# The logits' maxima over the partitions: one GpSimd instruction in place of transposes, diagonal tiles and products with ones

## The chip, the cores and the metric

One Trainium2 chip, all 8 NeuronCores. Each core runs the same program on its own batch row; nothing passes between the cores. The metric is the device time in microseconds of the slowest core, as a median of runs. Engines: PE (TensorE; PEld are its weight loads), ACT (ScalarE), DVE (VectorE), POOL (GpSimd), SP (SyncE, which issues most transfers).

## The reference

The input x has 8 rows of 512 tokens with 128 channels. It is normalised (layer norm) to xn, and the output is x + attention(xn) + soft mixture of experts(xn). The part that the change touches is the mixture's `combine`:

```python
logits = jnp.einsum('bmd,dnp->bmnp', x, phi)        # 512 tokens x 2048 slots a row
dispatch = jax.nn.softmax(logits, axis=0)           # over the 8 rows
combine = jax.nn.softmax(logits.reshape(bsz, m, n * p), axis=-1).reshape(bsz, m, n, p)
slots = jnp.einsum('bmd,bmnp->bnpd', x, dispatch)
y = jnp.einsum('bnpd,nde->bnpe', slots, W) + b[None, :, None, :]
out = jnp.einsum('bnpd,bmnp->bmd', y, combine)
```

`combine` is a softmax over all 64 x 32 = 2048 slots of a token, so each token's largest logit is taken off before the exponential.

## The kernel before

A core holds its own row's logits as `LT`, 128 partitions x 16 blocks x 512 tokens: the slots lie on the partitions, the tokens along the free dimension. A token's maximum therefore runs over 16 blocks and over 128 partitions.

Every engine works through an order written out by hand: `PE_TEXT`, `ACT_TEXT`, `DVE_TEXT`, `POOL_TEXT`, lists of steps with a name and a number. Engines meet by semaphores only. The steps that matter here:

- L0 to L7: own logits. PE multiplies, ACT copies into `LT` (`keep_logits`). max1 to max7 on DVE keep the running maximum of pairs of blocks in `top` (L798); after the last, L801 takes the maximum of `top`'s two halves.
- D0 to D55: differences of the logits to the 7 other rows, for the softmax over the rows. PE: six matmuls of 128x512 (L268 to L270) into a ring slot. ACT: exponential into `E` (L546), a ring of four buffers. DVE: addition to `acc` (L729 for the first of a chain, L733 for the others).
- A0 to A31: attention scores. PE L355 into a ring slot, two of them side by side; ACT exponential L539 into `probs`; PE multiplies with the values, pv0 to pv15 (L369).
- disp, low, slots, y: dispatch weights (ACT L554, L558, L559; DVE L779), slot inputs (PE L388 to L390, DVE copy L784), experts (PE L401, DVE L791).
- sub0 to sub3: DVE takes the maximum off four blocks of `LT` (L819); comb0 to comb3: ACT exponential of them (L587); C0 to C7: PE's combination (L447), into the output.

L, D and A share a PSUM ring of three slots, so a step k on PE waits until ACT has read step k - 3. All other results of PE pass through one bank, in PE's order: a step that writes it waits until the one before has been read.

The maximum over the partitions is made in two bank steps. maxT: PE turns `top` over in four transposes (L409), DVE reduces along the free dimension to `row_max` (L806) and multiplies the identity by it, four diagonal tiles (L810). maxB: PE multiplies a matrix of ones by the diagonal tiles (L417), which puts each token's maximum on all partitions, and DVE copies that to `top` (L814) for sub0 to sub3. PE's order around them:

```python
... pv9 D38 D39 D40 maxT D41 D42 pv10 pv11 A24
A25 maxB D43 A26 A27 slots1 D44 D45 D46 y1 pv12 A28 A29 D47 ...
```

DVE's order there is D35 D36 D37 maxT D38 D39 low3 D40 maxB sub0 D41 D42 D43 slots1 sub1, and ACT's is D38 D39 disp3 D40 D41 D42 A24 A25 yT2 D43 A26 A27 disp4. D42 on DVE opens a new `acc` buffer and waits for PE's slots1. POOL makes constants at the start and the inverse deviations of the eight rows (stats0 to stats7, L897 and L899) and two remainders of phi (L904); it has no step after stats7.

Of the kernel before, what the change touches and what calls it, by code (L numbers as in the profile page):

```python
# [7 lines left out]
F16 = mybir.dt.float16  # L8
# [8 lines left out]
P = 128  # L17
# [42 lines left out]
def diff_at(c, j, tp):  # L60
# [12 lines left out]
    xT0 L0 L1 qkv0 qkv1 qkv2 qkv3 L2 xT1 L3 L4 L5 L6 D0 stackT0 stackT1 L7 stackT2 D1 xT2 A0 A1 xT3 stackT3 A2  # L73
    D2 D3 D4 pv0 A3 A4 xT4 D5 pv1 A5 A6 xT5 D6 D7 pv2 A7 A8 xT6 D8 D9 A9 A10 pv3 xT7 D10 D11 D12 D13 D14 D15 A11
    D16 D17 pv4 D18 Y0 D19 D20 pv5 A12 A13 D21 D22 D23 D24 pv6 D25 D26 D27 A14 A15 slots0 D28 D29 D30 D31 pv7
    A16 A17 D32 D33 D34 D35 A18 A19 y0 pv8 A20 A21 Y1 D36 D37 A22 A23 pv9 D38 D39 D40 maxT D41 D42 pv10 pv11 A24
    A25 maxB D43 A26 A27 slots1 D44 D45 D46 y1 pv12 A28 A29 D47 pv13 A30 A31 Y2 D48 D49 pv14 pv15 D50 D51 D52 Y3
    D53 slots2 D54 D55 y2 C0 C1 AOT C2 proj C3 slots3 C4 y3 C5 C6 C7
"""
ACT_TEXT = """  # L80
# [9 lines left out]
    norm3 diff3 stats4 xT2 stats5 norm4 xT3 stats6 diff4 D0 norm5 D1 diff5 stats7 xT4 norm6 D2 diff6 D3 xT5 D4  # L90
    D5 norm7 diff7 xT6 D6 D7 xT7 D8 D9 D10 D11 D12 D13 D14 max1 D15 max2 D16 D17 D18 D19 D20 max3 own D21 vnorm
    Y0 low0 low1 D22 D23 D24 max4 D25 max5 D26 D27 D28 max6 D29 D30 D31 D32 slots0 low2 y0 Y1 D33 D34 max7 D35
    D36 D37 maxT D38 D39 low3 D40 maxB sub0 D41 D42 D43 slots1 sub1 D44 low4 y1 D45 D46 sub2 D47 low5 Y2 D48 D49
    Y3 D50 fin slots2 D51 D52 y2 D53 D54 D55 AOT low6 proj low7 sub3 slots3 y3 out
"""
POOL_TEXT = """
    stats0 phi2 stats1 phi3 stats2 stats3 stats4 stats5 stats6 stats7
"""

# [10 lines left out]
PE_PLAN, ACT_PLAN, DVE_PLAN, POOL_PLAN = parsed(PE_TEXT), parsed(ACT_TEXT), parsed(DVE_TEXT), parsed(POOL_TEXT)  # L111
RING = {s: k for k, s in enumerate(s for s in PE_PLAN if s[0] in ("L", "A", "D"))}

BANK_NAMES = ("xT", "qkv", "stackT", "Y", "slots", "y", "maxT", "maxB", "AOT", "proj")
BANK_WORK = [s for s in PE_PLAN if s[0] in BANK_NAMES]
BANKS = {s: k for k, s in enumerate(BANK_WORK)}
ON_SCALAR = ("qkv", "stackT")
# [13 lines left out]
def program(nc, x_own, x_rest, wq_t, wp_t, phi, W, b, out):  # L131
    ctx = ExitStack()
    with ctx:
        def sb(name, shape, dt=F32):
            return ctx.enter_context(nc.sbuf_tensor(name, shape, dt))

        def sem(name):
            return ctx.enter_context(nc.semaphore(name))
# [9 lines left out]
        qkv = nc.alloc_sbuf_tensor_at("qkv", [P, TT, 3 * C], F32, offset=at_disp)  # L148
        at_acc, acc = next_place(), sb("acc", [P, 2, TT, CW])
        disp_l = nc.alloc_sbuf_tensor_at("disp_l", [P, 2, TT, CW], F32R, offset=at_acc)  # L150
        ident, ident16, ones = sb("ident", [P, P]), sb("ident16", [P, P], F16), sb("ones", [P, P])
        x = sb("x", [P, TT, C])
        xn = sb("xn", [P, TT, C])
        dx = sb("dx", [P, 2, TT, C])
# [18 lines left out]
        Y = sb("Y", [P, TT, H, VC])  # L173
        vv, dots, inv_den = sb("vv", [P, TT * H]), sb("dots", [P, TT * H]), sb("inv_den", [P, TT * H])
        top = sb("top", [P, 2, NT])
        row_max = sb("row_max", [P, TT])
        inv_Z = sb("inv_Z", [P, TT])

        AO = work[:, 0]
        AOT = dx[:, 0].rearrange("p t c -> p (t c)")  # L180
        diag = top[:, 1].rearrange("p (t m) -> p t m", t=TT)
        max_all = top[:, 0]
        xn_h, xn_l = xn_split[:, 0], xn_split[:, 1]
        wq_raw = work[:].rearrange("p a t c -> p (a t c)")[:, 0:3 * C]
        phi_raw = acc[:, 1].rearrange("p t s -> p (t s)")
# [24 lines left out]
        bank_read, stats_out, aggr_out, norm_out = sem("bank_read"), sem("stats_out"), sem("aggr_out"), sem("norm_out")  # L210
        eps_out = sem("eps_out")
        wq_out, rms_out, split_out = sem("wq_out"), sem("rms_out"), sem("split_out")
        sum_out, top_out, rmax_out, diag_out = sem("sum_out"), sem("top_out"), sem("rmax_out"), sem("diag_out")
        vv_out, fin_out, invZ_out, total_out = sem("vv_out"), sem("fin_out"), sem("invZ_out"), sem("total_out")

        ident_out, consts, rstd_out, dx_out = sem("ident_out"), sem("consts"), sem("rstd_out"), sem("dx_out")
# [48 lines left out]
        def _(pe):  # L265
# [12 lines left out]
            def bank_slot(step):  # L278
                k = BANKS[step]
                if bank_before(k):  # L280
                    read_done(pe, bank_before(k))
                return bank_at(k)[:]
# [119 lines left out]
                                                slots_sb[:, e * NP:(e + 1) * NP], W_sb[:, c % W_RING, e, :], start=True, stop=True)  # L402
                last.then_inc(bank_filled, 1)

            def maxima_T(step):
                dst = bank_slot(step)
                pe.wait_ge(top_out, N_L)
                for t in range(TT):
                    last = nc.tensor.transpose(dst[:, t * P:(t + 1) * P], top[:, 0, t * P:(t + 1) * P], ident[:])  # L409
                last.then_inc(bank_filled, 1)  # L410

            def maxima_to_all(step):
                dst = bank_slot(step)
                pe.wait_ge(consts, 3)
                pe.wait_ge(diag_out, TT)
                for t in range(TT):
                    last = nc.tensor.matmul(dst[:, t * P:(t + 1) * P], ones[:], diag[:, t, :], start=True, stop=True)  # L417
                last.then_inc(bank_filled, 1)

            def attention_T(step):  # L420
                dst = bank_slot(step)
                pe.wait_ge(fin_out, 7)
# [12 lines left out]
            def combine(i):  # L435
                c, half = divmod(i, 2)
                pe.wait_ge(weights_out, c + 1)
                read_done(pe, ("y", c))
                if i == 0:
                    pe.wait_ge(consts, 4)  # L440
                    pe.wait_ge(yT_out, NHG)
                    pe.wait_ge(ring_read, len(RING) - 1)
                first = c * SUB + half * SUB // 2

                order = [(u, t) for u in range(first, first + SUB // 2) for t in range(TT)]
                for u, t in order if i < 2 * CH - 1 else sorted(order, key=lambda x: x[1]):
                    last = nc.tensor.matmul(comb_out(t), LT[:, u, t * P:(t + 1) * P], y[:, u, :], start=u == 0, stop=u == ST - 1)  # L447
                    if u == ST - 1:
                        last.then_inc(comb_done, 1)
# [5 lines left out]
            for step in PE_PLAN:  # L455
                name, n = step
                if name == "xT":
                    tokens_T(step)
                if name == "qkv":
                    qkv_products(step)  # L460
                if name == "L":
                    own_logits(step)
                if name == "D":
                    differences(step)
                if name == "stackT":
                    stack_T(step)
                if name == "A":
                    scores(step)
                if name == "pv":
                    weighted_values(n)  # L470
                if name == "Y":
                    heads_back(step)
                if name == "slots":
                    slots(step)
                if name == "y":
                    experts(step)
                if name == "maxT":
                    maxima_T(step)
                if name == "maxB":
                    maxima_to_all(step)  # L480
                if name == "AOT":
                    attention_T(step)
                if name == "proj":
                    project(step)
                if name == "C":
                    combine(n)

        @block.scalar
        def _(act):
# [25 lines left out]

            def values():
                read_done(act, ("qkv", TT - 1))
                act.wait_ge(consts, 5)
                copy(V_v, V_in).then_inc(V_out, 1)

            def stack_copy(step):
# [102 lines left out]
        def _(dve):  # L624
            def bank_full(step):
                k = BANKS[step]
                dve.wait_ge(bank_filled, k + 1)
                return bank_at(k)[:]
# [171 lines left out]
                    dve.wait_ge(top_out, u)  # L800
                    nc.vector.tensor_tensor(top[:, 0], top[:, 0], top[:, 1], ALU.max).then_inc(top_out, 1)  # L801

            def row_maxima(step):

                src = bank_full(step)
                nc.vector.tensor_reduce(row_max[:], src.rearrange("p (t s) -> p t s", t=TT), axis=AX.X, op=ALU.max).then_inc(bank_read, 1)  # L806
                read_done(dve, step)
                dve.wait_ge(ident_out, 2)
                for t in range(TT):
                    nc.vector.tensor_scalar(diag[:, t, :], ident[:], row_max[:, t:t + 1], None, ALU.mult).then_inc(diag_out, 1)  # L810

            def maxima_copy(step):
                src = bank_full(step)
                nc.vector.tensor_copy(max_all, src).then_inc(bank_read, 1)  # L814

            def subtract_max(c):
                read_done(dve, ("maxB", 0))
                part = LT[:, c * SUB:(c + 1) * SUB, :]
                nc.vector.tensor_tensor(part, part, max_all.unsqueeze(1).to_broadcast([P, SUB, NT]), ALU.subtract).then_inc(shift_out, 1)  # L819

# [19 lines left out]
            for step in DVE_PLAN:  # L840
# [38 lines left out]
                    add_bias(step)  # L879
                if name == "max":  # L880
                    running_max(n)
                if name == "maxT":
                    row_maxima(step)
                if name == "maxB":
                    maxima_copy(step)
                if name == "AOT":
                    attention_copy(step)
                if name == "proj":
# [5 lines left out]
        def _(gp):  # L894
# [6 lines left out]
            def phi_low(c):  # L901
                gp.wait_ge(phih_out, c + 1)
                s = slice(c * CW, (c + 1) * CW)
                nc.gpsimd.tensor_tensor(phi_l[:, s], phi_raw[:, s], phi_h[:, s].bitcast(F32), ALU.subtract).then_inc(phil_out[c], 1)  # L904

            def identity(t, done, at):
                nc.gpsimd.memset(t[:], 0.0).then_inc(done, 1)
                gp.wait_ge(done, at)
                nc.gpsimd.affine_select(out=t[:], in_=t[:], compare_op=ALU.not_equal, fill=1.0, base=0,
                                        pattern=[[-1, P]], channel_multiplier=1).then_inc(done, 1)  # L910
# [2 lines left out]
            nc.gpsimd.memset(minus_half[:], -0.5).then_inc(ident_out, 1)  # L913
            nc.gpsimd.memset(eps[:], LN_EPS).then_inc(ident_out, 1)
            identity(ident16, consts, 1)
            nc.gpsimd.memset(ones[:], 1.0).then_inc(consts, 1)
            nc.gpsimd.memset(y[:, :, C:CZ], 1.0).then_inc(consts, 1)
            nc.gpsimd.memset(V1[:], 1.0).then_inc(consts, 1)
            gp.wait_ge(ident_out, 4)
            for name, n in POOL_PLAN:  # L920
                if name == "stats":
                    inverse_std(n)
                if name == "phi":
                    phi_low(n)

# [22 lines left out]
```

## Time and profile before

| what | value |
|---|---|
| device time, median of 3 runs | 175.29 us (175.23 to 175.44) |
| profiled execution, slowest core, first to last instruction | 176.5 us |
| the same, all cores | 173.4 to 176.5 us |
| PE busy | 166.2 us, 94% |
| ACT busy | 139.5 us, 79% |
| DVE busy | 142.4 us, 81% |
| POOL busy | 14.8 us, 8%, all in the first 46 us |

The profile is of one execution, on its slowest core. A row of the time line gives the start in us from the span's start, the time busy, the engine, the line of the kernel, the operation, the tile written and those read, sizes, and in brackets how long the engine had been idle and whose end let it go on. Rows with x2 or more are neighbours merged into one, from the first start to the last end.

### The profile page before, as it was taken

Reading aid. Unit: us, or ns where it says so; the run is one execution under the profiler, and the core shown is the slowest. Engines: PE = TensorE matmul, PEld = TensorE weight load, DVE = VectorE, ACT = ScalarE, POOL = GpSimd, SP = SyncE. Lnnn points to the kernel's source line nnn. Section 1 sums busy time; section 2 is a strip of 40 time slices with the busy share of each in tenths; the row PEclk is TensorE's granted clock in tenths of the full one; section 3 lists DMA queues with packets and bytes.
Section 4 is the critical chain, followed back from the end, with each engine's and each line's share of the span. In section 5 each row is a group of like instructions: output and inputs, shape, how many; then the busy total and the mean of one; then the engine's idle time right before and its main releaser. Section 6 shows DMA issues by size and latency. Waiting matters only on the chain.

```text
span 176.5 us, 2854 instructions; the slowest of 8 cores (173.4 to 176.5 us)
## 1 busy us (share of the span) xinstructions
PE 166.2 (94%) x1020; PEld 122.2 (69%) x1020; DVE 142.4 (81%) x242; ACT 139.5 (79%) x154; POOL 14.8 (8%) x31
## 2 busy tenths in 40 slices
PE   6619999989999999999999999999999999999994
PEld 6407888765555876676785855866865588899893
DVE  2538399999998999599999759789899859997414
ACT  2313598999999979999998988999979995799400
POOL 4242700054200000000000000000000000000000
PEclk9985898999999989999999999999999999998999
DMA  5999800000003900000000006000006000000002
GB/s 163 159 345 173 151 21 4 0 0 0 0 6 126 340 9 0 6 0 0 0 0 0 4 0 238 0 4 2 0 4 238 0 0 0 4 2 4 0 0 59
DMA packets 5293, 9.09 MB, mean 51 GB/s; under 512 B 416, under 2 KB 3232, under 8 KB 4768
## 3 DMA queue, kind: packets, MB, share of 16 engines
q1 hardware_dynamic: 5136, 8.72, 18.0%
q10 hardware_dynamic: 144, 0.20, 0.3%
q8 instruction: 8, 0.13, 0.3%
q14 instruction: 5, 0.04, 0.1%
HBM read 8.65 MB, written 0.26 MB: 51 GB/s over the span
## 4 chain that ended last, share of the span: by engine, by line
PE 89%; DMA 5%; DVE 2%; ACT 1%; SPq 1%; issue 1%
PE ring L268 16%; PE ring L270 15%; PE ring L269 15%; PE pvb L369 9%; PE ring L447 6%; DMA W_sb<-x_rest 5%; PE ring L355 3%; PE ring L319 3%; PE ring L321 3%; PE bank L388 2%; PE ring L317 2%; PE pvb L447 2%; PE bank L401 2%; PE bank L389 2%; PE bank L390 2%; PE bank L295 1%
## 5 line engine op out<-in xcount | busy, mean ns | idle before, releaser
L546 ACT ACTIVATE E<-ring 128x1024 f32<-128x1024 f32 x56 | 55.8, 1031 | 7.2 <-PE ring L270 6.1
L733 DVE SCALAR_TENSOR_TENSOR acc<-E,acc 128x1024 f32<-128x1024 f32 x48 | 58.0, 1220 | 3.8 <-ACT E L546 3.2
L268 PE MATMUL ring<-phi_h,xT_h 128*128 128x512 f32 x112 | 46.3, 413 | 0.1
L270 PE MATMUL ring<-phi_h,xT_l 128*128 128x512 f32 x112 | 44.4, 396 | 0.0
L269 PE MATMUL ring<-phi_l,xT_h 128*128 128x512 f32 x112 | 44.3, 395 | 0.0
L539 ACT ACTIVATE probs<-ring 128x1024 f32<-128x1024 f32 x32 | 31.5, 1034 | 2.5 <-PE ring L355 2.1
L268 PEld LDWEIGHTS ring<-phi_h,xT_h 128*128 128x128 f32 x112 | 21.4, 191 | 8.9 <-issue 3.3
L270 PEld LDWEIGHTS ring<-phi_h,xT_l 128*128 128x128 f32 x112 | 21.4, 191 | 4.7
L269 PEld LDWEIGHTS ring<-phi_l,xT_h 128*128 128x128 f32 x112 | 21.4, 191 | 3.7
L369 PE MATMUL pvb<-probs,V 128*32 128x512 f32 x128 | 16.8, 608 | 0.0
L447 PE MATMUL ring<-y,LT 128*128 128x129 f32 x96 | 13.7, 283 | 0.0
L491 ACT ACTIVATE LT<-ring 128x1024 f32<-128x1024 f32 x8 | 8.1, 1023 | 6.3 <-PE ring L321 6.1
L447 PEld LDWEIGHTS ring<-y,LT 128*128 128x128 f32 x96 | 12.5, 199 | 0.0
L779 DVE TENSOR_TENSOR disp_l<-acc,disp_h 128x1024 fp32r<-128x1024 f32 x8 | 9.8, 1219 | 1.2 <-ACT acc L559 1.2
L319 PE MATMUL ring<-xT_l,phi_h 128*128 128x512 f32 x16 | 7.4, 465 | 3.0 <-DVE xT_l L664 3.0
L819 DVE TENSOR_TENSOR LT<-LT,top 128x2048 f32<-128x2048 f32 x4 | 9.1, 2285 | 0.0
L317 PE MATMUL ring<-xT_h,phi_h 128*128 128x512 f32 x16 | 7.3, 459 | 1.9 <-ACT xT_h L491 1.9
L587 ACT ACTIVATE LT<-LT 128x2048 f32<-128x2048 f32 x4 | 7.6, 1906 | 1.7 <-DVE LT L819 1.7
L634 DVE BATCH_NORM_STATS2 stats<-W_sb 128x6 f32<-128x128 f32 x28 | 6.0, 277 | 3.4 <-DMA W_sb<-x_rest 3.4
L355 PEld LDWEIGHTS ring<-stackT 32*128 32x128 f16 x64 | 1.7, 91 | 10.2 <-ACT E L546 6.2
L558 ACT ACTIVATE disp_h<-acc 128x1024 fp32r<-128x1024 f32 x8 | 8.5, 1061 | 0.3
L899 POOL TENSOR_TENSOR rstd<-rstd,minus_half 128x4 f32<-128x4 f32 x8 | 8.4, 1051 | 0.6
(125 smaller groups left out, 228.0 us busy)
## 6 DMA issues: line engine op xcount, KB each, us to landing
W_sb<-W SPq DMA_DIRECT2D x4, 1024.0 KB, 6.3
W_sb<-x_rest SPq DMA_DIRECT2D x7, 256.0 KB, 11.4
acc<-phi SPq DMA_DIRECT2D x4, 256.0 KB, 5.5
y<-b SPq DMA_DIRECT2D x4, 256.0 KB, 9.7
x<-x_own SPq DMA_DIRECT2D x1, 256.0 KB, 2.7
out<-x SPq DMA_DIRECT2D x4, 64.0 KB, 1.6
work<-wq_t ACTq DMA_DIRECT2D x1, 192.0 KB, 9.5
wp<-wp_t SPq DMA_DIRECT2D x1, 64.0 KB, 11.3
```

Source lines behind the costliest of these rows:

```text
L268: nc.tensor.matmul(dst, st_h, mv_h, start=True, stop=False)
L269: nc.tensor.matmul(dst, st_h, mv_l, start=False, stop=False)
L270: return nc.tensor.matmul(dst, st_l, mv_h, start=False, stop=True)
L317: nc.tensor.matmul(dst[:, n, :], phi_h[:, s], xT_h[:, 0, :], start=True, stop=False)
L319: nc.tensor.matmul(dst[:, n, :], phi_h[:, s], xT_l[:, 0, :], start=False, stop=False)
L369: last = nc.tensor.matmul(pvb[PAD * j:PAD * (j + 1), :], V1[:, kt, at:at + PAD], probs[:, probs_at(2 * u + j // 2), (j % 2) * NT:(j % 2 + ...
L447: last = nc.tensor.matmul(comb_out(t), LT[:, u, t * P:(t + 1) * P], y[:, u, :], start=u == 0, stop=u == ST - 1)
L539: nc.scalar.activation(probs[:, probs_at(a), :], src, ACT.Exp, scale=SCALE).then_inc(ring_read, 1)
L546: nc.scalar.activation(E[:, d % E_RING, :], src, ACT.Exp).then_inc(ring_read, 1)
L733: nc.vector.scalar_tensor_tensor(out=dst, in0=E[:, d % E_RING, :], scalar=MOST, in1=dst, op0=ALU.min, op1=ALU.add).then_inc(sum_out, 1)
L779: nc.vector.tensor_tensor(disp_l[:, c % 2, t, :], acc[:, c % 2, t, :], disp_h[:, t, :].bitcast(F32), ALU.subtract).then_inc(disp_low, 1)
L819: nc.vector.tensor_tensor(part, part, max_all.unsqueeze(1).to_broadcast([P, SUB, NT]), ALU.subtract).then_inc(shift_out, 1)
```

## The change

The two bank steps go. After the last running maximum POOL runs one instruction that takes the maximum of `top`'s first half over all 128 partitions and writes it to all of them, in `top`'s second half; `max_all` is now that half. sub0 to sub3 wait for it in place of maxB. The matrix `ones` with its memset, `row_max` and the diagonal tiles go, and the counts of the semaphore `consts` shrink by one.

```diff
@@ PE_TEXT, DVE_TEXT, POOL_TEXT
-    ... pv9 D38 D39 D40 maxT D41 D42 pv10 pv11 A24
-    A25 maxB D43 A26 A27 slots1 ...
+    ... pv9 D38 D39 D40 D41 D42 pv10 pv11 A24
+    A25 D43 A26 A27 slots1 ...
-    D36 D37 maxT D38 D39 low3 D40 maxB sub0 D41 ...
+    D36 D37 D38 D39 low3 D40 sub0 D41 ...
-    stats0 phi2 stats1 phi3 stats2 stats3 stats4 stats5 stats6 stats7
+    stats0 phi2 stats1 phi3 stats2 stats3 stats4 stats5 stats6 stats7 topall
@@
-        diag = top[:, 1].rearrange("p (t m) -> p t m", t=TT)
-        max_all = top[:, 0]
+        max_all = top[:, 1]
@@ PE
-            def maxima_T(step):
-                dst = bank_slot(step)
-                pe.wait_ge(top_out, N_L)
-                for t in range(TT):
-                    last = nc.tensor.transpose(dst[:, t * P:(t + 1) * P], top[:, 0, t * P:(t + 1) * P], ident[:])
-                last.then_inc(bank_filled, 1)
-
-            def maxima_to_all(step):
-                dst = bank_slot(step)
-                pe.wait_ge(consts, 3)
-                pe.wait_ge(diag_out, TT)
-                for t in range(TT):
-                    last = nc.tensor.matmul(dst[:, t * P:(t + 1) * P], ones[:], diag[:, t, :], start=True, stop=True)
-                last.then_inc(bank_filled, 1)
@@ DVE
-            def row_maxima(step):
...
-            def maxima_copy(step):
...
             def subtract_max(c):
-                read_done(dve, ("maxB", 0))
+                dve.wait_ge(all_top_out, 1)
@@ POOL
+            def maxima_of_all():
+
+                gp.wait_ge(top_out, N_L)
+                nc.gpsimd.partition_all_reduce(max_all, top[:, 0], P, bass.bass_isa.ReduceOp.max).then_inc(all_top_out, 1)
+
-            nc.gpsimd.memset(ones[:], 1.0).then_inc(consts, 1)
```

## Rows read from the trace of the kernel before

**Rows 1.** The page, chain that ended last: shares of the span by engine.

```profile
PE 89%; DMA 5%; DVE 2%; ACT 1%; SPq 1%; issue 1%
```

**Rows 2.** Table by stretch: busy us (instructions) of PE, PEld, DVE, ACT, POOL; clock; DMA.

```profile
116.00:120.00 4.00, 4.00 (x30) 1.74 (x28) 3.97 (x7) 4.00 (x5) 0.00 (x0) 1.00 0.00 0
```

**Rows 3.** Time line of PE, 114 to 123 us.

```profile
114.03 0.39 PE L269 MATMUL ring<-phi_l,xT_h 128*128 128x512 f32 x1
...
114.25 0.39 PE L270 MATMUL ring<-phi_h,xT_l 128*128 128x512 f32 x1
...
114.48 0.60 PE L409 MATMUL bank<-ident,top 128*128 128x128 f32 x4
...
115.15 0.39 PE L269 MATMUL ring<-phi_l,xT_h 128*128 128x512 f32 x1
...
119.62 0.40 PE L355 MATMUL ring<-stackT 32*128 32x512 f16 x4
...
119.94 1.16 PE L417 MATMUL bank<-top,ones 128*128 128x128 f32 x8
...
120.86 0.48 PE L268 MATMUL ring<-phi_h,xT_h 128*128 128x512 f32 x1
...
122.43 0.40 PE L355 MATMUL ring<-stackT 32*128 32x512 f16 x4
```

**Rows 4.** Time line of PE, the same neighbours with nothing between them.

```profile
131.64 0.40 PE L355 MATMUL ring<-stackT 32*128 32x512 f16 x4
131.97 0.50 PE L268 MATMUL ring<-phi_h,xT_h 128*128 128x512 f32 x1
```

**Rows 5.** Time line of ACT, 109 to 134 us.

```profile
109.02 1.02 ACT L546 ACTIVATE E<-ring 128x1024 f32<-128x1024 f32 x1 [0.33 <-PE ring L270]
...
117.24 2.83 ACT L546 ACTIVATE E<-ring 128x1024 f32<-128x1024 f32 x3
120.05 1.95 ACT L539 ACTIVATE probs<-ring 128x1024 f32<-128x1024 f32 x2
...
132.07 1.94 ACT L539 ACTIVATE probs<-ring 128x1024 f32<-128x1024 f32 x2 [0.96 <-PE ring L355]
```

**Rows 6.** Time line of PE's weight loads: one that waited for ACT.

```profile
110.23 0.19 PEld L268 LDWEIGHTS ring<-phi_h,xT_h 128*128 128x128 f32 x1 [0.84 <-ACT E L546]
```

**Rows 7.** Time line of DVE, 110 to 129 us.

```profile
110.04 0.69 DVE L801 TENSOR_TENSOR top<-top 128x512 f32<-128x512 f32 x1
...
111.37 2.48 DVE L733 SCALAR_TENSOR_TENSOR acc<-E,acc 128x1024 f32<-128x1024 f32 x2
...
115.12 0.69 DVE L806 TENSOR_REDUCE row_max<-bank 128x4 f32<-128x512 f32 x1 [1.27 <-PE bank L409]
...
122.02 2.29 DVE L819 TENSOR_TENSOR LT<-LT,top 128x2048 f32<-128x2048 f32 x1
...
125.87 0.69 DVE L729 TENSOR_SCALAR acc<-E 128x1024 f32<-128x1024 f32 x1 [0.42 <-PE bank L390]
...
127.74 0.68 DVE L784 COPY slots_sb<-bank 128x512 f32<-128x512 f32 x1
```

**Rows 8.** Time line of POOL; the last row is its last instruction.

```profile
9.07 1.26 POOL L904 TENSOR_TENSOR phi_l<-acc,phi_h 128x512 fp32r<-128x512 f32 x1 [2.97 <-ACT phi_h L491]
...
40.03 0.55 POOL L897 TENSOR_TENSOR rstd<-mean_var,eps 128x4 f32<-128x4 f32 x1 [1.37 <-DVE mean_var L637]
...
44.51 0.20 POOL L897 TENSOR_TENSOR rstd<-mean_var,eps 128x4 f32<-128x4 f32 x1 [2.51 <-DVE mean_var L637]
44.78 1.01 POOL L899 TENSOR_TENSOR rstd<-rstd,minus_half 128x4 f32<-128x4 f32 x1
```

**Rows 9.** Time line of PE: the experts' products y1.

```profile
129.77 1.08 PE L401 MATMUL bank<-W_sb,slots_sb 128*32 128x128 f32 x32
```

**Rows 10.** Time line of DVE: a subtraction with two inputs in SBUF.

```profile
39.87 0.65 DVE L658 TENSOR_TENSOR dx<-xn_other,xn 128x512 f32<-128x512 f32 x1
```

**Rows 11.** DMA issues: tile, engine, operation, count, KB each, median us to landing.

```profile
W_sb<-W SPq DMA_DIRECT2D x4, 1024.0 KB, 6.3
```

More of the change, by code:

```diff
@@ L75 @@
     D16 D17 pv4 D18 Y0 D19 D20 pv5 A12 A13 D21 D22 D23 D24 pv6 D25 D26 D27 A14 A15 slots0 D28 D29 D30 D31 pv7
-    A16 A17 D32 D33 D34 D35 A18 A19 y0 pv8 A20 A21 Y1 D36 D37 A22 A23 pv9 D38 D39 D40 maxT D41 D42 pv10 pv11 A24
-    A25 maxB D43 A26 A27 slots1 D44 D45 D46 y1 pv12 A28 A29 D47 pv13 A30 A31 Y2 D48 D49 pv14 pv15 D50 D51 D52 Y3
+    A16 A17 D32 D33 D34 D35 A18 A19 y0 pv8 A20 A21 Y1 D36 D37 A22 A23 pv9 D38 D39 D40 D41 D42 pv10 pv11 A24
+    A25 D43 A26 A27 slots1 D44 D45 D46 y1 pv12 A28 A29 D47 pv13 A30 A31 Y2 D48 D49 pv14 pv15 D50 D51 D52 Y3
     D53 slots2 D54 D55 y2 C0 C1 AOT C2 proj C3 slots3 C4 y3 C5 C6 C7
@@ L92 @@
     Y0 low0 low1 D22 D23 D24 max4 D25 max5 D26 D27 D28 max6 D29 D30 D31 D32 slots0 low2 y0 Y1 D33 D34 max7 D35
-    D36 D37 maxT D38 D39 low3 D40 maxB sub0 D41 D42 D43 slots1 sub1 D44 low4 y1 D45 D46 sub2 D47 low5 Y2 D48 D49
+    D36 D37 D38 D39 low3 D40 sub0 D41 D42 D43 slots1 sub1 D44 low4 y1 D45 D46 sub2 D47 low5 Y2 D48 D49
     Y3 D50 fin slots2 D51 D52 y2 D53 D54 D55 AOT low6 proj low7 sub3 slots3 y3 out
@@ L112 @@
 RING = {s: k for k, s in enumerate(s for s in PE_PLAN if s[0] in ("L", "A", "D"))}
-BANK_NAMES = ("xT", "qkv", "stackT", "Y", "slots", "y", "maxT", "maxB", "AOT", "proj")
+BANK_NAMES = ("xT", "qkv", "stackT", "Y", "slots", "y", "AOT", "proj")
 BANK_WORK = [s for s in PE_PLAN if s[0] in BANK_NAMES]
@@ L150, in program @@
         disp_l = nc.alloc_sbuf_tensor_at("disp_l", [P, 2, TT, CW], F32R, offset=at_acc)
-        ident, ident16, ones = sb("ident", [P, P]), sb("ident16", [P, P], F16), sb("ones", [P, P])
+        ident, ident16 = sb("ident", [P, P]), sb("ident16", [P, P], F16)
         x = sb("x", [P, TT, C])
@@ L175, in program @@
         top = sb("top", [P, 2, NT])
-        row_max = sb("row_max", [P, TT])
         inv_Z = sb("inv_Z", [P, TT])
@@ L212, in program @@
         wq_out, rms_out, split_out = sem("wq_out"), sem("rms_out"), sem("split_out")
-        sum_out, top_out, rmax_out, diag_out = sem("sum_out"), sem("top_out"), sem("rmax_out"), sem("diag_out")
+        sum_out, top_out, all_top_out = sem("sum_out"), sem("top_out"), sem("all_top_out")
         vv_out, fin_out, invZ_out, total_out = sem("vv_out"), sem("fin_out"), sem("invZ_out"), sem("total_out")
@@ L439, in combine @@
                 if i == 0:
-                    pe.wait_ge(consts, 4)
+                    pe.wait_ge(consts, 3)
                     pe.wait_ge(yT_out, NHG)
@@ L476, in _ @@
                     experts(step)
[L477 to L480, printed above, removed]
                 if name == "AOT":
@@ L517, in values @@
                 read_done(act, ("qkv", TT - 1))
-                act.wait_ge(consts, 5)
+                act.wait_ge(consts, 4)
                 copy(V_v, V_in).then_inc(V_out, 1)
@@ L801, in running_max @@
                     nc.vector.tensor_tensor(top[:, 0], top[:, 0], top[:, 1], ALU.max).then_inc(top_out, 1)
-            def row_maxima(step):
[L805 to L810, printed above, removed]
-            def maxima_copy(step):
-                src = bank_full(step)
-                nc.vector.tensor_copy(max_all, src).then_inc(bank_read, 1)
             def subtract_max(c):
-                read_done(dve, ("maxB", 0))
+                dve.wait_ge(all_top_out, 1)
                 part = LT[:, c * SUB:(c + 1) * SUB, :]
@@ L881, in _ @@
                     running_max(n)
[L882 to L885, printed above, removed]
                 if name == "AOT":
@@ L924, in _ @@
                     phi_low(n)
+                if name == "topall":
+                    maxima_of_all()
 def kernel(L0_attn_x, L0_attn_w_qkv, L0_attn_w_proj, L0_ffn_phi, L0_ffn_W, L0_ffn_b):
```

## The prediction

> **What bounds the kernel now.** I read the page first. Its chain of work that ended last gives PE 89% of the span [rows 1], so only time taken from PE, or a new wait of PE, moves the end. The table by stretches shows what else is full where the change lies: between 116 and 120 us PE and ACT are busy for all of the 4 us and DVE for 3.97 [rows 2]. Three engines are full at once there, so time freed on one may be refused by another. I therefore read the time lines of PE, ACT and DVE from 108 to 136 us side by side, for which engine is late at each hand-over. A letter with a number is a step of the plans (D43: the differences, A24: a score, pv: weighted values); PE fills three ring slots, so a step may start only when ACT has read the step three before it.
>
> **What is removed on PE.** maxT: the four transposes of L409 lie between the last matmul of D40 and D41. Two neighbouring matmuls start 0.22 us apart; from D40's last to D41's second it is 0.90 where two steps of 0.22 would do [rows 3], so maxT costs 0.45. maxB: from the score pair (L355) to D43's first matmul it is 119.62 to 120.86, 1.24 us [rows 3]; the same neighbours without maxB between them, A29 and D47, are 131.64 to 131.97, 0.33 us [rows 4]. So the products with ones cost 0.91. PE is relieved of 1.36 us.
>
> **What of it reaches the end.** Not all, because ACT is full. Without maxT, A24 and A25 start at 119.62 - 0.45 = 119.17, and PE would be ready for D43 at 119.50. D43's slot is the one of D42, which ACT reads as the third of three E steps from 117.24 to 120.07 [rows 5]. PE starts 0.19 after such a read: ACT's step of 109.02 ends at 110.04, and the weight load waiting for it starts at 110.23 [rows 5, 6]. So D43 starts at 120.26, and its matmuls take until A26 as long as now (120.86 to 122.43, 1.57): 121.83. A27 comes next and needs the slot of A25. ACT's spacing of E steps is (2.83 - 1.02) / 2 = 0.905, so it could take A24 at 117.24 + 3 x 0.905 = 119.95; it took it at 120.05 because PE was late, and the pair took 1.95 [rows 5]. Now the pair ends at 121.90, A27 may start at 122.09, and PE, which issued it at 122.43 [rows 3], gains **0.34 us**. The other 1.02 turns into PE waiting for ACT. From there on PE waits for nobody: ACT, which ran with hardly a gap, is the one that waits at 132.07, 0.96 us for a score of PE [rows 5], and it follows PE. So 0.34 us is what the end keeps, if the maxima come in time.
>
> **What is added.** One instruction of POOL, topall, on 128x512 values. It waits for L801, which ends at 110.73 [rows 7]. The trace shows no instruction of this kind. The nearest row by shape is POOL's subtraction on 128x512, 1.26 us [rows 8]. From below topall is one such pass, 1.26. From above: halving 128 partitions takes seven steps, seven passes, 8.8 us. I take three passes (inside a core's partitions, between them, and out again), 3.8 us, nearer to the one row there is than seven are. POOL's queue holds only topall by then (its last step before starts at 44.78 [rows 8]), so nothing queues behind it on POOL. Its wait moves to DVE: sub0, and behind it D41, D42, D43 and the copy of slots1, which PE's y1 needs.
>
> **How late it may be.** First the late limit. From sub0's start at 122.02 to the end of that copy (127.74 + 0.68) DVE needs 6.40 us, of which 0.42 is a wait [rows 7]: 6.0. PE starts y1 at 129.77 [rows 9], after the gain at 129.43, and needs the copy 0.19 sooner: 129.24. So topall may end at 123.2 and costs 1 us per us beyond. Second, an early limit, if topall holds DVE up. The rows show one direction of such a hold: POOL's addition of 0.20 us took 0.55 at 40.03, while DVE ran a subtraction with both inputs in SBUF from 39.87 to 40.52 [rows 8, 10]; it ended 0.06 after DVE. If the reverse holds too, DVE's two-input additions D36, D37 and D38 stand still while topall reads. They take 1.24 each [rows 7], 3.7 for three. E has four buffers, so ACT's D42, at 117.24 + 2 x 0.905 = 119.05, needs D38's addition. So topall must end by 115.3. It gets its turn between L801's end and D36's start at 111.37; I take the later. It may last 3.9 us: the 3.8 fits with 0.1 to spare, and beyond that each us is one us of ACT, and of PE behind it.
>
> The Trainium skill, SBUF — State Buffer, Who interferes with whom, says that a DVE instruction with two SBUF inputs and a GpSimd instruction that reads SBUF exclude each other for a whole instruction, whichever came first. By that rule the early limit of 115.3 is the one that counts, without it 123.2; at 3.8 us both give 0.34, at 8.8 us the rule gives 4.6 us more and its absence nothing. The 0.55 for 0.20 agrees in the one direction that a row shows.
>
> **What costs nothing.** On DVE the row maxima with their wait of 1.27 us [rows 7], the four diagonal tiles and the copy go. If DVE is held up for 3.8 us it stands where it stood; if not it is some 3.5 us early, and the next thing it meets is the wait for PE at D42 (0.42 now [rows 7]). Neither is on PE's chain: cover is ACT, full until 131. Without that cover (ACT faster) PE's whole 1.36 would count. The dropped memset of ones is at the start of POOL's queue, where POOL waits for DVE. The renumbered bank makes slots1 wait for an earlier reader, long done. No transfer is added by the diff.
>
> **The sum.** The profiled execution took 176.5 us on its slowest core; 176.5 - 0.34 = 176.1. The measured median, 175.29, is 1.2 below that execution, and the same microseconds come off it: **174.95**. A measurement of this kernel tells about 0.2%, 0.35 us, from no change, so the forecast lies on that bound; its own range is 174.4 to 175.4.
>
> **The rivals.**
> 1. *Slower by the hold.* Place: DVE's D36 to D38 at 111.4. If topall holds DVE longer than 3.9 us, ACT's D42 is late and PE's D43 with it; the gain is gone at 4.2 us, and 8.8 us would give 174.95 + 4.9 = 179.9. For it: the margin is 0.1, and DVE is at 3.97 of 4. Against: only the reverse direction has a row. Chance 10%.
> 2. *Code that is not there.* A kind of instruction that POOL has not run yet may need code to be brought in, before topall or, to put the old back, at the end. No row of before shows POOL waiting for code. Nothing is the lower bound; the largest transfer of the kernel, 6.3 us to landing [rows 11], the upper. In POOL's silence from 45.8 on it is hidden. After the wait for the maxima: 110.8 + 6.3 + 3.8 = 120.9, still before 123.2, so it costs nothing unless it runs into DVE's additions as in rival 1. At the end of the program nothing covers it: 174.95 + 6.3 = 181.3. Chance that it costs: 4% before topall, 8% at the end. The Trainium skill, GPSIMD Engine Reference, Instruction dispatch, gives a first call of freshly loaded code some 6 us; by that figure the end would be 180.9, as an estimate, and no run here shows it yet.
> 3. *A slow form.* POOL's power takes 1.01 us for 4 columns [rows 8], 0.25 a column. At that rate 512 columns are 129 us, topall ends at 240, 117 after its limit, and the time is about 292. Against: the subtraction runs at 0.0025 a column. Chance 3%. The Trainium skill, GPSIMD Engine Reference, Cross-partition, has a reduction over partitions of 2048 columns at 247.7 us, which speaks against the change: a quarter of it, 62 us as an estimate, would give about 225.
> 4. *More than forecast.* Were ACT less tight than its rows say, PE's whole 1.36 would count: 173.9. Against: ACT shows hardly a gap from 112 to 131. Chance 3%.
>
> **How the numbers follow.** The forecast has 72%: 36 of it faster by over 0.2%, 33 within, 3 slower. Rival 1: 8 slower, 2 within. Rival 2: 11 slower, 1 within. Rival 3: 3 slower. Rival 4: 3 faster. Together faster 0.39, same 0.36, slower 0.25. The range starts at 174.4 and reaches into rival 1, to 177.5; outside stay rival 4, rival 3, the 8 at the end of the program, and some 6 of the upper parts of 1 and 2.
>
> **What would show it.** Right: A26 and A27 issued some 0.3 us sooner against L801 than now, a wait of PE before D43, ACT's gap at 132 shrunk from 0.96 to about 0.6, topall between 1.3 and 3.9 us. If DVE is held, D36 starts when topall ends and sub0 is no sooner than now; if not, sub0 comes some 3 us sooner. Wrong: a wait of ACT for DVE ahead of D42 (rival 1), a gap on POOL ahead of topall or work of POOL after the last store (rival 2), DVE waiting at sub0 past 123 (rivals 2, 3).

## The result, and the profile after

The kernel after takes **180.58 us** (median of 4 runs, 179.92 to 181.22), the kernel before 175.26 in the same runs (174.72 to 175.44). The ratio is **1.030, 95% interval 1.027 to 1.033**: 5.3 us slower, where 174.95 was forecast. The profiled execution of after has a span of 179.0 us on its slowest core and a time of 180.76, 1.8 above that span. The profiled execution of before had 176.5 on its slowest core and 173.4 on its fastest; with the same 1.8 on top only the fast end fits its timed 175.3. So spans are compared below with two cores of before: core 6, the slowest, and core 2, the fastest.

The page's chain of work that ended last tells at once that something new stands in the way. PE's share fell from 89% [rows 1], and a share of "issue", waiting for nothing that the profile shows, came up:

```profile
PE 77%; issue 9%; DVE 9%; ACT 3%; POOL 0%; POOLq 0%; DVEq 0%; ACTq 0%
```

The chain in order of time says where (start, us, what):

```profile
1.19 12.53 issue
13.72 0.28 POOL ident L876
14.06 5.48 PE ring L437 x24
```

It is at the other end of the program from the change. POOL's first instructions are the ones that make the identity matrices and the constants; the time line of POOL in after:

```profile
0.72 0.20 POOL L874 MEMSET ident<- 128x128 f32 x1 [0.29 <-POOLq L911]
13.72 0.28 POOL L876 TENSOR_SCALAR_AFFINE_SELECT ident<-ident 128x128 f32<-128x128 f32 x1 [12.79 <-issue]
...
115.13 2.13 POOL L871 PARTITION_ALL_REDUCE top<-top  x1 [63.48 <-DVE top L780]
```

and the same instruction in before, on both cores read here:

```profile
1.18 0.29 POOL L909 TENSOR_SCALAR_AFFINE_SELECT ident<-ident 128x128 f32<-128x128 f32 x1 [0.24 <-POOL ident L907]
```

The memset runs at 0.72 as ever; the affine select, the first of POOL's instructions after it, then stands for 12.79 us with nothing to wait for, and on the other seven cores for 10.80 to 12.49 us. All of PE stands behind it, as PE's warm-up (L437, L454 in before) waits for POOL's constants. The time line of PE, first before (core 6), then after:

```profile
1.53 4.66 PE L454 MATMUL ring<-ident 128*128 128x128 f32 x24 [1.53 <-POOL eps L914]
...
13.07 0.80 PE L319 MATMUL ring<-xT_l,phi_h 128*128 128x512 f32 x1 [3.04 <-DVE xT_l L664]
13.66 0.63 PE L321 MATMUL ring<-xT_h,phi_l 128*128 128x512 f32 x1
...
28.07 0.41 PE L268 MATMUL ring<-phi_h,xT_h 128*128 128x512 f32 x1
```

```profile
14.05 5.49 PE L437 MATMUL ring<-ident 128*128 128x128 f32 x24 [14.05 <-POOL eps L881]
...
21.69 0.49 PE L317 MATMUL ring<-xT_l,phi_h 128*128 128x512 f32 x1 [0.30 <-DVE xT_l L643]
22.02 0.39 PE L319 MATMUL ring<-xT_h,phi_l 128*128 128x512 f32 x1
...
34.06 0.39 PE L266 MATMUL ring<-phi_h,xT_h 128*128 128x512 f32 x1
```

How the 12.5 us shrink to 5, as start times of the same step, and how much later after is:

| step | before, core 6 | before, core 2 | after, core 1 | later than core 6 / core 2 |
|---|---|---|---|---|
| POOL's first affine select | 1.18 | 1.18 | 13.72 | 12.5 / 12.5 |
| PE's first product with xT_l | 13.07 | 12.15 | 21.69 | 8.6 / 9.5 |
| PE's D0 | 28.07 | 25.95 | 34.06 | 6.0 / 8.1 |
| DVE's last running maximum | 110.04 | 108.21 | 114.30 | 4.3 / 6.1 |
| end of the span | 176.5 | 173.4 | 179.0 | 2.5 / 5.6 |

Three things give time back. First, before waits at the start in any case: DVE there stands for the transfer of the other rows until 11.29, ahead of its part of xT_l, and PE for xT_l (3.04 us in the row above); in after the transfer has long landed. That is worth 3 to 4 us. Second, the granted clock. The table by stretch, with the granted clock third from the end, has before (core 6) and after:

```profile
10.00:15.00 5.00, 1.96 (x6) 1.55 (x6) 2.89 (x14) 0.00 (x0) 1.55 (x3) 0.70 1.00 311
15.00:20.00 5.00, 4.95 (x16) 3.95 (x15) 3.48 (x19) 2.45 (x4) 2.62 (x4) 0.62 1.14 157
```

```profile
10.00:15.00 5.00, 0.95 (x4) 0.95 (x5) 0.00 (x0) 0.39 (x1) 1.14 (x7) 1.00 0.96 331
15.00:20.00 5.00, 5.00 (x26) 4.96 (x24) 3.35 (x9) 0.00 (x0) 2.79 (x4) 1.00 1.17 176
```

In before PE had stood for 1.90 and 3.04 us behind its warm-up and ran its first products partly at the lower level (1.2 GHz; 0.63 us a product above); in after the warm-up ends right where the work begins, and the products take 0.39. From 30 to 110 us before was granted 0.97, after 1.00. Third, from the last running maximum to the end after gains 1.8 us on core 6 and 0.5 on core 2. On core 6 the clock is a part of that again (0.94, 0.90 and 0.87 in the stretches of 10 us from 150 on); core 2 was granted 1.00 there, and its 0.5 us are the change's own, below.

**The place of the change.** In after DVE's time line reads

```profile
114.30 0.69 DVE L780 TENSOR_TENSOR top<-top 128x512 f32<-128x512 f32 x1
...
115.62 5.73 DVE L712 SCALAR_TENSOR_TENSOR acc<-E,acc 128x1024 f32<-128x1024 f32 x4
...
123.90 2.29 DVE L785 TENSOR_TENSOR LT<-LT,top 128x2048 f32<-128x2048 f32 x1
```

and PE's

```profile
123.41 0.45 PE L353 MATMUL ring<-stackT 32*128 32x512 f16 x4
124.38 0.50 PE L266 MATMUL ring<-phi_h,xT_h 128*128 128x512 f32 x1 [0.52 <-ACT E L525]
...
125.96 0.63 PE L353 MATMUL ring<-stackT 32*128 32x512 f16 x4
...
133.57 1.08 PE L399 MATMUL bank<-W_sb,slots_sb 128*32 128x128 f32 x32
135.45 0.39 PE L353 MATMUL ring<-stackT 32*128 32x512 f16 x4
```

Counted from the end of the last running maximum (110.73 before, 114.99 after), A24 comes 8.89 us later in before and 8.42 in after, D43 10.13 and 9.39, A26 11.70 and 10.97, y1 19.04 and 18.58, A28 20.91 and 20.46 [rows 3, 4, 7, 9]. So 0.45 us are kept at A28, where 0.34 were forecast. The wait that was to take back the rest is there: 0.52 of PE for ACT's E ahead of D43. ACT's gap before A28, 0.96 [rows 5], is now 0.77:

```profile
135.88 1.94 ACT L518 ACTIVATE probs<-ring 128x1024 f32<-128x1024 f32 x2 [0.77 <-PE ring L353]
```

### The profile page after: what moved, and what is told of

Same layout as the page of the kernel before. It is cut to its first block, busy times and chain, and to the rows that moved or that the text cites. A ratio compares the mean times of both kernels' runs of the same rounds, so it can differ in the third digit from the quotient of the medians.

```text
span 179.0 us, 2823 instructions; the slowest of 8 cores (176.4 to 179.0 us)
## 1 busy us (share of the span) xinstructions
PE 160.0 (89%) x1008; PEld 117.4 (66%) x1008; DVE 141.8 (79%) x236; ACT 139.6 (78%) x154; POOL 17.8 (10%) x31
## 4 chain that ended last, share of the span: by engine, by line
PE 77%; issue 9%; DVE 9%; ACT 3%; POOL 0%; POOLq 0%; DVEq 0%; ACTq 0%
PE ring L266 14%; PE ring L268 13%; PE ring L267 13%; PE pvb L367 8%; PE ring L430 5%; PE ring L437 3%; PE ring L353 3%; PE bank L386 2%; PE bank L399 2%; PE pvb L430 2%; PE bank L388 2%; PE bank L387 2%; PE bank L293 2%; DVE probs L694 1%; ACT E L525 1%
## 5 line engine op out<-in xcount | busy, mean ns | idle before, releaser
L712 DVE SCALAR_TENSOR_TENSOR acc<-E,acc 128x1024 f32<-128x1024 f32 x48 | 58.7, 1235 | 2.7 <-ACT E L525 2.0
L266 PE MATMUL ring<-phi_h,xT_h 128*128 128x512 f32 x112 | 45.7, 408 | 0.5 <-ACT E L525 0.5
L268 PE MATMUL ring<-phi_h,xT_l 128*128 128x512 f32 x112 | 43.8, 391 | 0.0
L267 PE MATMUL ring<-phi_l,xT_h 128*128 128x512 f32 x112 | 43.7, 390 | 0.0
L437 PE MATMUL ring<-ident 128*128 128x128 f32 x24 | 5.5, 428 | 14.1 <-POOL eps L881 14.1
L437 PEld LDWEIGHTS ring<-ident 128*128 128x128 f32 x24 | 5.2, 331 | 14.1 <-POOL eps L881 14.1
L430 PEld LDWEIGHTS ring<-y,LT 128*128 128x128 f32 x96 | 11.9, 192 | 0.0
L470 ACT ACTIVATE xT_h<-bank 128x512 fp32r<-128x512 f32 x6 | 3.6, 601 | 9.8 <-PE bank L293 9.8
L620 DVE TENSOR_SCALAR xn<-x,mean_var,rstd 128x128 f32<-128x128 f32 x4 | 2.1, 577 | 9.7 <-POOL rstd L861 9.7
L861 POOL TENSOR_TENSOR rstd<-rstd,minus_half 128x4 f32<-128x4 f32 x8 | 9.5, 1184 | 0.6
```

Of the source, the lines that this page charges most:

```text
L266: nc.tensor.matmul(dst, st_h, mv_h, start=True, stop=False)
L267: nc.tensor.matmul(dst, st_h, mv_l, start=False, stop=False)
L268: return nc.tensor.matmul(dst, st_l, mv_h, start=False, stop=True)
L437: nc.tensor.matmul(ring[:, n % RING_SLOTS, 0, 0:P], ident[:], ident[:], start=True, stop=True)
L470: return nc.scalar.activation(dst, src, ACT.Copy)
L712: nc.vector.scalar_tensor_tensor(out=dst, in0=E[:, d % E_RING, :], scalar=MOST, in1=dst, op0=ALU.min, op1=ALU.add).then_inc(sum_out, 1)
```

## The experiments

Its rivals put the loss on the path of the maxima themselves (the hold on DVE, or maxima that come late), or on the clock. These runs are of another chip, on which the kernel before takes about 184 us, so each is read against the runs of before beside it. The kernel after itself was not run there; that the loss exists on that chip too is what the third run shows.

**Set put back behind the maxima.** The kernel after, and:

```diff
+from concourse import library_config, mybir
                 nc.gpsimd.partition_all_reduce(max_all, top[:, 0], P, bass.bass_isa.ReduceOp.max).then_inc(all_top_out, 1)
+                nc.gpsimd.load_library(library_config.standard)
```

> The kernel after, with the ordinary POOL code set loaded again right behind topall, in POOL's idle time. Theory A (the loss is at the start: the program ends with the code set of topall in POOL, and the next execution's first ordinary POOL instruction that needs the other set, the identity at 1.2 us, waits 12.5 us for it): the identity starts at 1.2 us as in the kernel before, and the time is 175.3 minus the 0.3 to 0.5 us that PE saves: 174.8 to 175.0. Rival B (every execution of a program with two code sets loads at its start, whatever the one before it left): the start still waits 12.5 us, 180.6. Rival C (the late start is absorbed by transfers that are awaited until 11 us anyway, and the loss is in topall and the wait of sub0): the start is early and the time still about 180.

Measured 183.54 us against 183.75: ratio 0.9975 (0.9946 to 1.0003). The affine select starts at 1.43, where it was 13.72 in after and 1.18 in before:

```profile
1.43 0.29 POOL L877 TENSOR_SCALAR_AFFINE_SELECT ident<-ident 128x128 f32<-128x128 f32 x1 [0.49 <-POOL ident L875]
```

One line leaves nothing of a loss of 3%, and nothing on the path of the maxima was touched.

**An ordinary instruction behind the maxima.** The kernel after, and an addition on 128x4 values into an unused tile:

```diff
+                nc.gpsimd.tensor_tensor(spare[:], eps[:], eps[:], ALU.add)
```

> The kernel after, with one small addition (128x4, into a tile that nobody reads) on POOL right behind topall; it needs the ordinary code set, so that is loaded before it. The gap between topall's end and the small addition is the length of a load in the middle of the program, when no transfer stream runs. Theory A: the same start and time as the kernel that loads it without the addition, 174.8 to 175.0 by fast runs, and a gap of 6 to 13 us; if the 12.5 us at the start were lengthened by the transfers of the start (x, phi, the other rows), the gap is clearly shorter than 12.5; if not, it is 12.5. Rival B: the start still waits and the time is 180.6.

One run, 184.30 us, inside the runs of before beside it (182.96 to 185.45). POOL's time line has the wait itself, out of everyone's way:

```profile
114.81 2.13 POOL L872 PARTITION_ALL_REDUCE top<-top  x1 [68.14 <-DVE top L781]
123.54 0.35 POOL L873 TENSOR_TENSOR spare<-eps 128x4 f32<-128x4 f32 x1 [6.61 <-issue]
```

The first ordinary instruction behind the maxima stands for 6.61 us with nothing to wait for (up to 7.34 on the other cores), and the affine select at the start of an execution is at 1.42. The Trainium skill, GPSIMD Engine Reference, Instruction dispatch, gives the first call of freshly loaded code about 6 us; this row is near that, and the 12.79 at the start of after is twice that.

**The kernel before with such an instruction added.** It keeps its transposes and products; POOL runs the all-partition maximum on 64 columns into an unused tile, and the copy of maxB waits for it.

```diff
+                dve.wait_ge(all_top_out, 1)
                 nc.vector.tensor_copy(max_all, src).then_inc(bank_read, 1)
...
+                gp.wait_ge(top_out, N_L)
+                nc.gpsimd.partition_all_reduce(spare[:], top[:, 0, 0:64], P, bass.bass_isa.ReduceOp.max).then_inc(all_top_out, 1)
```

> The kernel before with both ways: maxT, maxB, the row maxima, the diagonal tiles and the copy stay and are used, and POOL runs the instruction over the partitions as well, on 64 of the 512 columns into a tile that nobody reads (only the copy to top waits for it, some 8 us after it ends). Theory A: the start waits as in the kernel after, and the time is that of the kernel after plus the 0.3 to 0.5 us of PE that are not saved here: 180.9 to 181.1. Rival C (the loss is in how sub0 and DVE get the maxima): 175.3, as before.

Measured 189.18 us, ratio 1.030 (1.025 to 1.036): the loss without the change.

```profile
11.80 0.28 POOL L917 TENSOR_SCALAR_AFFINE_SELECT ident<-ident 128x128 f32<-128x128 f32 x1 [10.88 <-issue]
...
118.39 0.87 POOL L912 PARTITION_ALL_REDUCE spare<-top  x1 [68.29 <-DVE top L803]
```

**The set put back at the very end.** The kernel after, the load only once all of the output has been added:

```diff
+                gp.wait_ge(total_out, TT)
+                nc.gpsimd.load_library(library_config.standard)
```

> The kernel after, with the ordinary code set loaded again only when DVE has added up the last output, some 3 us before the end. It tells what the prediction left open: whether a load at the very end is paid for. If the end of the execution does not wait for the load and the next execution starts late enough: 174.8 to 175.0, as with the load right behind topall. If the end waits: that plus what of the load reaches past the last store, 3 to 10 us, so 178 to 185. If the load still runs when the next execution starts: its identity starts later than 1.2 us but before 13.7.

Measured 183.71 us, ratio 0.9986 (0.9954 to 1.0017); the affine select starts at 1.42. DVE's last addition ends at 179.92 us of a span of 182.0, so at most 2.1 us of the kernel can cover the load, and still it is not paid for within what these runs resolve. So it is the start that costs, not the end.

**A late start without any code.** The kernel before, with twelve powers on 128x4 values on POOL ahead of the identity matrices (`DELAY = 12`):

```diff
+            for n in range(DELAY):
+                gp.wait_ge(idle_out, n + 1)
+                nc.gpsimd.tensor_tensor(spare[:, TT:2 * TT], spare[:, 0:TT], spare[:, 0:TT], ALU.pow).then_inc(idle_out, 1)
```

> The kernel before, without any change of the maxima, but POOL runs 12 powers (128x4, 1.01 us each in the profile of before, about 13 us with their waits) ahead of the identity. POOL is as late at the start as in the kernel after and loads no code. Theory D (the late start alone is the loss; loading does nothing else): the time of the kernel after plus the PE time that is not saved here, ratio 1.030 to 1.034 of before. Rival E (the load slows the input transfers too, and that is a good part of the loss): clearly less, ratio under 1.02.

Measured 191.30 us against 184.16, ratio 1.039 (1.033 to 1.044), more than expected, but the identity came later than in after too:

```profile
0.92 13.44 POOL L918 TENSOR_TENSOR spare<-spare 128x4 f32<-128x4 f32 x12
...
14.78 0.29 POOL L912 TENSOR_SCALAR_AFFINE_SELECT ident<-ident 128x128 f32<-128x128 f32 x1 [0.16 <-POOL ident L910]
```

A start 13.6 us later (14.78 - 1.18) costs 7.1 us here, 10.6 us (11.80 - 1.18) cost 5.4 in the kernel before with the added maximum, and 12.5 cost 5.3 in after on its chip: 0.4 to 0.5 us per us of late identity. With code to load (5.4 of 10.6) and without (7.1 of 13.6) the price on this chip is the same, 0.51 and 0.52: the lateness is the loss, whatever makes POOL late. It is an average and not a slope, as the first 3 to 4 us are waited for in any case, and a higher granted clock gives some back. Inside the profiled execution of after, where every core was granted 0.999 or more, core 0 waited 10.80 us and has a span of 176.4, core 1 12.79 and 179.0: there the last 2.0 us of lateness go with 2.6 us of span.

**The clock at the start.** `WARM_UP = 12` to `WARM_UP = 32`, in the kernel with the set put back and in the kernel before: PE's warm-up goes on until its first work.

> The kernel with the ordinary code set loaded again behind topall, and PE's 12 warm-up products of the start made 32, so that PE works until about 10.5 us, shortly before the first logits at 13 us. In the profile of before the granted clock was 0.70 and 0.62 from 10 to 20 us, in that of after, where the warm-up ended right before the work, 1.00. Theory F (that clock returned a part of the 12.5 us to the kernel after): the first 12 matmuls of the logits run at 0.23 instead of 0.43 us apart, 2.4 us, and the time falls by 1 to 2.5 us against 0.9975: ratio 0.983 to 0.992. Rival: the start hangs on transfers and DVE, and the clock there is worth nothing: 0.9975; or the longer warm-up delays the first transposes: above 1.

> The kernel before with 32 warm-up products instead of 12, nothing else. Theory F: 1 to 2.5 us less than before, ratio 0.986 to 0.994, so that the full clock of the start is no effect of the changed maxima. Rival: 1.000.

Measured 182.46 us, ratio 0.9923 (0.9889 to 0.9956), and 182.69, ratio 0.9919 (0.9882 to 0.9956). The table by stretch of the second; in the same stretches the kernel with the set put back had 0.50 and 0.60 on this chip, and before 0.70 and 0.62 on the other:

```profile
10.00:15.00 5.00, 4.00 (x25) 3.20 (x25) 3.50 (x15) 0.78 (x2) 2.02 (x3) 1.00 0.92 299
15.00:20.00 5.00, 4.96 (x26) 4.04 (x25) 3.74 (x19) 4.20 (x7) 3.40 (x5) 1.00 1.07 173
```

Both are faster than the runs of before beside them. Here is the clock that after was given at its start by accident, had without the late start, and worth 0.8%. It covers the start alone: from 30 to 110 us these two were granted 0.90, where after had 1.00. That the two are equal says that the change itself, with the set put back, is worth nothing that these runs can tell.

**Late maxima.** The kernel with the set put back, the all-partition maximum seven and then fourteen times in a row (`LATE = 7`, `LATE = 14`; the result is the same):

```diff
+                for n in range(LATE):
+                    if n:
+                        gp.wait_ge(all_top_out, n)
+                    nc.gpsimd.partition_all_reduce(max_all, top[:, 0], P, bass.bass_isa.ReduceOp.max).then_inc(all_top_out, 1)
```

> The kernel with the ordinary code set loaded again behind topall (0.9975 of before), but topall runs seven times in a row, each waiting for the one before, and sub0 waits for the last. One took 2.13 us in the profile of after, with its wait about 2.2, so the last ends some 15.5 us after the maxima are ready, in the time line of before at 126.2 us. The prediction put the limit at 123.2 and 1 us per us beyond it: 3.0 us slower than with one topall, ratio 1.014 to 1.015. If the cover is larger than that: 0.9975. If every topall also holds DVE's additions for the 0.7 us that the first one did, ACT's D42 is late as well: over 1.02.

> The kernel after with the ordinary set loaded back behind the maxima, and the instruction over the partitions run fourteen times in a row on the same values in place of once (the result is the same). Seven of them took 14.1 us, so fourteen take about 28.3 us and end 28.3 us after the last running maximum. Theory L1, the late limit of the prediction (the maxima may end 12.5 us after the last running maximum, 110.73 to 123.2, and 1 us of the end is lost per us beyond): 15.8 us late, so about 1.08 to 1.09 of the kernel before. Theory L2, the limit is right but a delay is given back later, as seven in a row suggested (1.7 us late by the limit, PE waited 0.9 us for the slot copy, the ratio was 0.999): clearly less than that, 1.03 to 1.06, with PE waiting some 14 us for the slot copy. Theory L3, DVE's held additions cost as well (each was 0.8 us longer): over 1.09.

Seven: 183.99 us, ratio 0.9992 (0.9953 to 1.003), less than expected. Fourteen: 201.09 us against 184.40, ratio 1.086 (1.075 to 1.097), as the limit has it. Waits of PE on the slowest core, seven and then fourteen:

```profile
PE bank L400 <- DVE slots_sb L764: 0.9, 1, 0.9
```

```profile
PE bank L400 <- DVE slots_sb L764: 13.3, 1, 13.3
```

The limit has to be counted from the last running maximum, 12.5 us behind it (123.2 - 110.73), as this chip is later at that point. The fourteen end 27.25 us behind it (114.34 to 141.59), 14.8 over the limit, and PE waits for 13.3 us of them at y1, the place that was named. The time grew by more, 16.7 us (201.09 - 184.40); the granted clock was 0.50 from 140 to 150 us, where the kernel with the set put back had 1.00, and what of the rest that explains was not separated. The seven were 1.7 over the limit (115.16 to 129.29), and PE waited 0.9 on this core, 0.5 or not at all on cores 4 to 7. How much of that reached the end is open: 0.9992 and 0.9975 lie within each other's intervals. The time line of DVE with fourteen also measures the hold:

```profile
114.98 7.88 DVE L713 SCALAR_TENSOR_TENSOR acc<-E,acc 128x1024 f32<-128x1024 f32 x4
...
124.76 2.06 DVE L713 SCALAR_TENSOR_TENSOR acc<-E,acc 128x1024 f32<-128x1024 f32 x1
...
141.62 2.29 DVE L786 TENSOR_TENSOR LT<-LT,top 128x2048 f32<-128x2048 f32 x1 [14.80 <-POOL top L875]
...
149.63 1.22 DVE L713 SCALAR_TENSOR_TENSOR acc<-E,acc 128x1024 f32<-128x1024 f32 x1
```

While POOL works an addition takes 2.06 in place of 1.22, and about one is done per all-partition maximum. The maxima are held far less: six of the fourteen ran beside such two-input instructions, 2.02 us each (114.48 to 126.58), and eight alone, 1.88 each (126.58 to 141.59).

## Why the prediction was wrong

**The step that failed** is rival 2, "Code that is not there", which the sum put at nothing. It had the right mechanism, code of another kind that must be put back, and asked for its place within one execution: "before topall or, to put the old back, at the end". The place is the beginning of the next execution, where POOL's first affine select waited 12.79 us on the slowest core, and 5.3 us of lateness reached the end. Under what costs nothing the prediction came by that place, "the dropped memset of ones is at the start of POOL's queue, where POOL waits for DVE", but weighed it for the memset that leaves it, and never for what the change could bring to it. POOL's first instructions there, identity and constants, come ahead of any wait for DVE and are what PE waits for (its first row in before, at 1.53, names POOL's eps), so nothing covers that stretch but PE's own later wait for the transfers. That a kernel is executed again and again, and finds POOL as its predecessor left it, was not thought of.

**The price of that rival** was bounded by a transfer of 6.3 us and would have given 181.3; 180.58 is near it by accident. That transfer was the largest and not the slowest: in the same view the other rows (W_sb<-x_rest), sent at the start, took 11.4 us to land. The start came 12.5 us late, of which 5.3 remain, by the table above. Put at the end of the program the load cost nothing that can be told, against the 6.3 of the text.

**Code ahead of the maxima** cost nothing, as the text said: the first all-partition maximum starts at 115.13, 0.14 behind the maximum that it waits for; no row shows a load there, and whatever had to be brought in must lie in POOL's 63 us of silence.

**The local gain** was right in sign, place and nearly in size: 0.45 us at A28 for 0.34, with PE's wait for ACT before D43 and A27's wait for ACT's pair as worked out. One term was mis-sized, the 0.19 us that PE starts behind ACT's read. D43 started 0.06 behind it (124.38, the E steps ending at 124.32), and A27's weight load too (126.21, the pair ending at 126.15):

```profile
121.49 2.83 ACT L525 ACTIVATE E<-ring 128x1024 f32<-128x1024 f32 x3
124.20 1.95 ACT L518 ACTIVATE probs<-ring 128x1024 f32<-128x1024 f32 x2
126.21 0.09 PEld L353 LDWEIGHTS ring<-stackT 32*128 32x128 f16 x2 [0.15 <-ACT probs L518]
```

So D43 gained 0.74 and A26 0.73 where 0.60 was worked out, and A27's wait leaves 0.45 of it where 0.34 was. ACT's gap before A28 shrank to 0.77 and not to 0.6, as ACT's own three E steps ahead of it end 0.26 sooner too (131.11 before, 135.11 after, against the last running maximum). The times say less than the rows: with the set put back the ratio is 0.9975 and its interval reaches 1.0003, so a gain of 0.34 us is neither shown nor refuted by them.

**The length of the all-partition maximum** was taken as 3.8 us and is 2.13, inside its bounds.

**The hold of DVE** exists and is smaller than the early limit took it: four additions that take about 5.0 [rows 7, two in 2.48] took 5.73 in after, so 0.8 of the 2.13 us and not all of it. D36 started at 115.62, inside the maximum's time, not at its end. The Trainium skill, SBUF — State Buffer, SBUF: two separate sides, has the two exclude each other for a whole instruction. In the rows of the fourteen they overlap, with an addition done every 1.97 us (7.88 / 4) beside a maximum of 2.02, where one behind the other would take 1.22 + 1.88. sub0 came 2.4 us sooner where some 3 was worked out, counted from the last running maximum (8.91 for 11.29), and without a wait.

**The late limit** and its place are borne out by fourteen in a row, where PE waits for 13.3 of the 14.8 us; the price at the end, 16.7, may also hold what the clock cost. Seven in a row do not test it closely.

## What to carry to other kernels

POOL kept its code from one execution to the next in these runs (the first affine select at 13.72 us in after, at 1.43 with the set put back), so a new kind of POOL instruction anywhere in a kernel can be paid for at the first one that needs the ordinary code, at the start of the next execution, where often nothing covers it. Load the ordinary set back in POOL's idle time: one line was worth some 3% here. And look for a change's cost in what the whole chain starts from, not only where the change lies: the first row of a time line that says "issue" with a long wait is the place.

## What the runs showed of the hardware

- The wait for POOL's code was 6.61 to 7.34 us over the cores in the middle of a program, with the DMA engines idle (busy share 0.01 from 117 to 124 us). At the start it was 10.80 to 12.79 us in after, and 10.04 to 12.69 in the kernel before with the added maximum, while the DMA engines were busy with the inputs (busy share 0.96 in the row of after from 10 to 15 us). That those transfers lengthen it was not tried by itself. POOL's memsets ahead of the wait did not need that code: in after the one of the identity matrix ran at 0.72 us, in before at 0.74.
- The all-partition maximum on POOL takes 2.13 us for 128x512 values and 0.87 for 128x64, so as an estimate from these two about 2.8 ns a column, (2.13 - 0.87) / 448, and 0.7 us besides. Run in a row, it took 1.88 us each.
- Held up by that instruction, a DVE addition with two inputs in SBUF took 2.06 us in place of 1.22, and the instruction 2.02 in place of 1.88: DVE paid 0.84 and POOL 0.14.
- A pause of PE between its warm-up and its first work was worth 0.8% of the time. On the same chip the granted clock was 0.50 and 0.60 from 10 to 20 us behind such a pause (2.57 us, in the kernel with the set put back), and 1.00 where the warm-up went on until the work began.
